# Layer norm of the next sequence moved one slot earlier and onto ScalarE and GpSimd in a self-attention stage

## The edit

The third V group is made whole in slot 3, the layer norm's transposes move from slot 5 to slot 4, its scale and shift from DVE to ACT, its low part from DVE to POOL, its statistics from slot 2 to slot 1 and, with the normalisation, to a place ahead of `lo(1)`. POOL's weight split is cut into four pieces: one each in slots 0, 1, 3 and 4, or four in slots 6 and 7 in a stage's first sequence. These, the statistics' power, the bias and the low part now stand between the two `over_sum` of a slot.

```diff
-A_V = {0: (0, 1), 1: (1, 0), 2: (1, 1), 3: (2, 0), 4: (2, 1), 5: (3, None), 7: (0, 0)}
-A_LN, A_LN_USE = 5, 6
+A_V = {0: (0, 1), 1: (1, 0), 2: (1, 1), 3: (2, None), 5: (3, None), 7: (0, 0)}
+A_LN, A_LN_USE = 4, 5
...
+A_PIECES = {0: (0,), 1: (1,), 3: (2,), 4: (3,)}
+A_PIECES_FIRST = {6: (0, 1), 7: (2, 3)}
...
+        def ln_raw_act(act, st, use):
+            act.wait_ge(v_full, use)
+            gb = pk[:, (st - 1) * 4:st * 4] if st else pn[:, :]
+            for c in range(2):
+                act.activation(htr[:, c, :], vb[:, c * S:(c + 1) * S], ACT.Identity, bias=gb[:, 2 + c:3 + c],
+                               scale=gb[:, c:c + 1]).then_inc((v_hi, v_free)[c], 1)
...
+        def split_piece(pool, reg, dst, before, i):
...
+            if i % 2 == 0:
...
+                pool.tensor_tensor(hi, src, ones[:, :].to_broadcast([P, 512]), ALU.mult).then_inc(w_hi, 1)
+                return
+            pool.wait_ge(w_hi, n * 2 + half_ + 1)
+            last = pool.tensor_tensor(lo, src, f(hi), ALU.subtract)
...
 a_slot_act:                 (after exp(0), before hi(1))
+            if new and s == A_LN:
+                ln_raw_act(act, 1 if mode == "last" else 0, a.vuses + A_LN_USE)
...
 a_slot_dve:
+            if new:
+                inverse(0)
             if s == 2 and mode != "first":
                 residual(dve, a_op, a.pairs, a_xr, b - 1, a.biases)
-            if new:
-                inverse(0)
...
+            if new and s == 1:
+                ln_stats(dve, following(b, mode), a.lns + 1)
+            if new and s == 3:
+                ln_apply(dve, following(b, mode), a.lns + 1)
             if at(1):
                 lo(1)
                 add(1, 0)
-            if new and s == A_LN:
-                ln_raw(dve, 1 if mode == "last" else 0, a.vuses + A_LN_USE, vb, v_full, v_hi, v_free)
...
-            if new and s == 2:
-                ln_stats(dve, following(b, mode), a.lns + 1)
-            if new and s == 3:
-                ln_apply(dve, following(b, mode), a.lns + 1)
...
-            if new and s == 6:
-                ln_lo(dve, a.lns + 1)
...
 a_slot_pool:
             if new:
                 over_sum(0)
+                for i in (A_PIECES_FIRST if mode == "first" else A_PIECES).get(s, ()):
+                    split_piece(pool, W1, b * CH, l * PER_LAYER + b + NA_HIGH + NA_LOW, i)
+                if s == 2:
+                    ln_rstd(pool, a.lns + 1)
+                if s == 5:
...
+                    add_bias(pool, b, 0)
+                if s == 6:
+                    ln_lo(pool, a.lns + 1)
                 over_sum(1)
...
-            if new and s == 2:
-                ln_rstd(pool, a.lns + 1)
-            if new and s in (6, 7):
-                split_half(pool, W1, b * CH, l * PER_LAYER + b + NA_HIGH + NA_LOW, s - 6)
-            if new and s == 4:
...
-                add_bias(pool, b, 0)
```

More of the change, by code:

```diff
@@ L49 @@
 LAYER_USES = 2 * QK_USES + B
-A_V = {0: (0, 1), 1: (1, 0), 2: (1, 1), 3: (2, 0), 4: (2, 1), 5: (3, None), 7: (0, 0)}
-A_VNTH = {0: 1, 1: 2, 2: 3, 3: 4, 4: 5, 5: 7, 7: 8}
-A_LN, A_LN_USE = 5, 6
-A_V_DONE = [1, 3, 5, 7]
-A_VUSES = 8
+A_V = {0: (0, 1), 1: (1, 0), 2: (1, 1), 3: (2, None), 5: (3, None), 7: (0, 0)}
+A_VNTH = {0: 1, 1: 2, 2: 3, 3: 4, 5: 6, 7: 7}
+A_LN, A_LN_USE = 4, 5
+A_V_DONE = [1, 3, 4, 6]
+A_VUSES = 7
 B_VUSES = 5
@@ L275, in xs @@
             return xres[:, bass.ds(b, 1), :, :].rearrange("p o q c -> p (o q) c")
+        vb = pv[1]
         def ln_stats(dve, b, n):
@@ L321, in ln_hi, with ln_lo @@
             act.activation(hTh[:, :, :], htr[:, :, :], ACT.Copy).then_inc(ln_hh, 1)
-        def ln_lo(dve, n):
-            dve.wait_ge(ln_hh, n + 1)
-            dve.tensor_tensor(hTl[:, :, :], htr[:, :, :], f(hTh[:, :, :]), ALU.subtract).then_inc(ln_hT, 1)
+        def ln_lo(eng, n):
+            eng.wait_ge(ln_hh, n + 1)
+            eng.tensor_tensor(hTl[:, :, :], htr[:, :, :], f(hTh[:, :, :]), ALU.subtract).then_inc(ln_hT, 1)
         def first_dst(k):
@@ L342, in split_half @@
             pool.tensor_tensor(hi, src, ones[:, :].to_broadcast([P, 512]), ALU.mult).then_inc(w_hi, 1)
+            pool.wait_ge(w_hi, n * 2 + half_ + 1)
+            last = pool.tensor_tensor(lo, src, f(hi), ALU.subtract)
+            if half_:
+                last.then_inc(w_lo, 1)
+        def split_piece(pool, reg, dst, before, i):
+            n, half_ = before + i // 4, i // 2 % 2
+            src = staged[:, half_ * 512:(half_ + 1) * 512]
+            if isinstance(dst, int):
+                hi, lo = (w[:, dst + half_ * 512:dst + half_ * 512 + 512] for w in reg)
+            else:
+                hi, lo = (w[:, bass.ds(dst + half_ * 512, 512)] for w in reg)
+            if i % 2 == 0:
+                if half_ == 0:
+                    pool.wait_ge(stg_in, (n - 2) * 16)
+                pool.tensor_tensor(hi, src, ones[:, :].to_broadcast([P, 512]), ALU.mult).then_inc(w_hi, 1)
+                return
             pool.wait_ge(w_hi, n * 2 + half_ + 1)
@@ L391, in a_qk_dve @@
                 .then_inc(pj_free, 1)
-        vb = pv[1]
         def a_v_pe(pe, v, use, ln):
@@ L533, in a_slot_act @@
                 exp(0)
+            if mode == "first" and s == 2:
+                act.wait_ge(par_in, a.l * 32 + 32)
+                act.wait_ge(pn_in, a.l * 16 + 16)
+            if new and s == A_LN:
+                ln_raw_act(act, 1 if mode == "last" else 0, a.vuses + A_LN_USE)
             if at(1):
@@ L592, in a_slot_dve @@
                 top(1)
+            if new:
+                inverse(0)
             if s == 2 and mode != "first":
                 residual(dve, a_op, a.pairs, a_xr, b - 1, a.biases)
-            if new:
-                inverse(0)
+            if mode == "first" and s == 1:
+                dve.wait_ge(x_rest, 16)
+            if new and s == 1:
+                ln_stats(dve, following(b, mode), a.lns + 1)
+            if new and s == 3:
+                ln_apply(dve, following(b, mode), a.lns + 1)
             if at(1):
@@ L607, in a_slot_dve @@
                 inverse(1)
-            if mode == "first" and s == 2:
-                dve.wait_ge(x_rest, 16)
-                dve.wait_ge(par_in, a.l * 32 + 32)
-            if new and s == 2:
-                ln_stats(dve, following(b, mode), a.lns + 1)
-            if new and s == 3:
-                ln_apply(dve, following(b, mode), a.lns + 1)
             if new and s in A_V and not (s == 7 and mode == "last"):
                 a_v_dve(dve, A_V[s], a.vuses + A_VNTH[s])
-            if new and s == 6:
-                ln_lo(dve, a.lns + 1)
             if at(1):
@@ L661, in a_slot_pool @@
                 over_sum(0)
+                for i in (A_PIECES_FIRST if mode == "first" else A_PIECES).get(s, ()):
[3 more added lines that the diff above has]
+                if s == 5:
+                    if mode == "first":
+                        pool.wait_ge(par_in, a.l * 32 + 32)
+                    pool.wait_ge(ln_nm, a.lns + 1)
+                    add_bias(pool, b, 0)
+                if s == 6:
+                    ln_lo(pool, a.lns + 1)
                 over_sum(1)
@@ L668, in a_slot_pool @@
                 pair_lo(pool, a_oh, a_ol, g + 1, (s - 1) % 2)
-            if new and s == 2:
-                ln_rstd(pool, a.lns + 1)
-            if new and s in (6, 7):
-                split_half(pool, W1, b * CH, l * PER_LAYER + b + NA_HIGH + NA_LOW, s - 6)
-            if new and s == 4:
-                if mode == "first":
-                    pool.wait_ge(par_in, a.l * 32 + 32)
-                pool.wait_ge(ln_nm, a.lns + 1)
-                add_bias(pool, b, 0)
         BQ, BK, BV, BO = 0, 2 * CH, 4 * CH, 6 * CH
```

## The program it belongs to

```python
for i in range(4):
    h = _ln(x, ln1_g[i], ln1_b[i])
    q, k, v = jnp.split(h @ w_qkv[i], 3, axis=-1)        # 16 heads of 64
    x = _mha(_heads(q), _heads(k), _heads(v)) @ w_sa_o[i] + b_sa_o[i] + x
    h = _ln(x, ln2_g[i], ln2_b[i])
    k, v = jnp.split(context @ w_kv[i], 2, axis=-1)
    x = _mha(_heads(h @ w_q[i]), _heads(k), _heads(v)) @ w_ca_o[i] + b_ca_o[i] + x
    h = _ln(x, ln3_g[i], ln3_b[i])
    x = gelu(h @ w_ff1[i] + b_ff1[i]) @ w_ff2[i] + b_ff2[i] + x
```

## The kernel as it stood

| | before |
|---|---|
| time, median of 3 runs | 3536.37 us (3535.82 to 3541.88) |
| profiled execution, time | 3535.95 us |
| its span in the trace | 3534.1 us |
| PE busy in the span | 3240.2 us (92%) |
| DVE / ACT / POOL busy | 2702.2 / 2422.4 / 2162.6 us (76 / 69 / 61%) |
| mean granted TensorE clock | 0.978 of full speed |
| one sequence of self-attention (162.05 to 215.00 us): length | 52.95 us |
| in it, PE / DVE / ACT / POOL busy | 48.79 / 42.58 / 38.92 / 34.34 us |
| granted clock in it | 1.00 |

### Its profile

How to read it: one execution, slowest core, us unless ns; L and a number is a source line. 1 busy time by engine, 2 the same in 40 slices (tenths; PEclk the granted TensorE clock), 3 DMA queues, 4 the chain that set the end, 5 groups by cost and what they waited for, 6 DMA issues and landing times.

```text
span 3534.1 us, 88016 instructions
## 1 busy us (share of the span) xinstructions
PE 3240.2 (92%) x26618; PEld 3048.4 (86%) x26618; DVE 2702.2 (76%) x6732; ACT 2422.4 (69%) x8311; POOL 2162.6 (61%) x2686
## 2 busy tenths in 40 slices
PE   7999999988899989999899989999899999999888
PEld 6888889988788889988788879999788888998877
DVE  6887878866788768865777868886688787886677
ACT  6777778845677768853777768873577776884455
POOL 6666667765666657765666656766566665766311
PEclk9999999999999989999999999999999998999999
DMA  2000000000000000000000000000100000000100
GB/s 96 7 12 12 7 19 18 12 7 24 19 6 12 12 13 18 12 13 6 31 12 6 12 13 19 14 17 1 33 10 12 8 11 19 18 12 13 67 13 12
DMA packets 20723, 59.73 MB, mean 17 GB/s; under 512 B 3120, under 2 KB 7216, under 8 KB 20528
## 3 DMA queue, kind: packets, MB, share of 16 engines
q1 hardware_dynamic: 18656, 55.75, 4.7%
q10 hardware_dynamic: 1872, 1.62, 0.2%
HBM read 55.26 MB, written 2.10 MB: 16 GB/s over the span
## 4 chain that ended last, share of the span: by engine, by line
PE 57%; DVE 15%; issue 13%; ACT 8%; POOL 6%; DMA 0%; POOLq 0%; DVEq 0%; ACTq 0%; SPq 0%
PE pj L228 5%; PE sc L473 5%; PE pt L458 4%; PE pj L229 4%; PE pj L230 4%; PE po L228 3%; PE po L229 3%; PE po L230 3%; PE sc L228 3%; PE pv L448 3%; PE sc L230 2%; PE sc L229 2%; POOL prob L654 2%; PE pt L757 2%; PE pv L449 2%
## 5 line engine op out<-in xcount | busy, mean ns | idle before, releaser
L654 POOL TENSOR_TENSOR prob<-prob,rsum 128x512 f32<-128x512 f32 x512 | 546.7, 1071 | 485.5 <-DVE rsum L570 485.5
L526 ACT ACTIVATE prob<-sc,nmax 128x256 f32<-128x256 f32 x1024 | 478.3, 477 | 255.5 <-DVE nmax L565 255.3
L574 DVE TENSOR_TENSOR ptl<-pt,pth 128x512 fp32r<-128x512 f32 x512 | 353.8, 691 | 139.2 <-ACT pth L514 130.9
L565 DVE TENSOR_REDUCE nmax<-sc 128x2 f32<-128x512 f32 x512 | 350.7, 686 | 88.4 <-PE sc L473 76.6
L643 POOL TENSOR_TENSOR otl<-otr,oth 128x256 fp32r<-128x256 f32 x512 | 376.5, 735 | 40.2
L638 POOL TENSOR_TENSOR oth<-otr,ones 128x256 fp32r<-128x256 f32 x512 | 314.0, 613 | 135.8 <-DVE otr L582 123.4
L514 ACT ACTIVATE pth<-pt 128x512 fp32r<-128x512 f32 x512 | 306.4, 598 | 131.8 <-PE pt L458 123.9
L458 PE MATMUL pt<-ident,prob 128*128 128x128 f32 x2048 | 312.4, 275 | 62.7 <-POOL prob L654 40.3
L902 POOL TENSOR_TENSOR prob<-prob,rsum 128x308 f32<-128x308 f32 x256 | 179.0, 699 | 303.8 <-DVE rsum L852 303.8
L448 PE MATMUL pv<-pth,vhl 128*128 128x256 f32 x1024 | 297.7, 313 | 49.2 <-DVE otr L582 26.1
L835 ACT ACTIVATE prob<-sc,nmax 128x77 f32<-128x77 f32 x1024 | 319.1, 324 | 19.8 <-DVE nmax L863 13.7
(11 more groups left out here) (236 smaller groups left out, 13042.1 us busy)
## 6 DMA issues: line engine op xcount, KB each, us to landing
staged<-in_wts SPq DMA_DIRECT2D x83, 512.0 KB, 3.3
landed<-in_wts SPq DMA_DIRECT2D x11, 512.0 KB, 6.4
out_y<-otr SPq DMA_DIRECT2D x8, 256.0 KB, 2.1
xres<-in_x SPq DMA_DIRECT2D x1, 1792.0 KB, 12.1
brow<-in_rows ACTq DMA_DIRECT2D x4, 384.0 KB, 3.9
prob<-in_wts SPq DMA_DIRECT2D x2, 512.0 KB, 3.7
prob<-in_ctx_t SPq DMA_DIRECT2D x1, 312.0 KB, 5.7
brow<-in_ctx_t SPq DMA_DIRECT2D x1, 312.0 KB, 6.3
```

The costliest lines, as they stand in the source:

```text
L526: last = act.activation(prob[:, j, q * S:(q + 1) * S], sc[j][:, q * S:(q + 1) * S], ACT.Exp, bias=nmax[:, j, q:q + 1], accum_out=psums[:, ...
L565: dve.tensor_reduce(nmax[:, j, 0:2], sc[j][:, :].rearrange("p (q k) -> p q k", q=2), AX.X, ALU.max, negate=True).then_inc(a_mx, 1)
L574: dve.tensor_tensor(ptl[:, j, :], pt[j][:, :], f(pth[:, j, :]), ALU.subtract).then_inc(a_pl, 1)
L654: pool.tensor_tensor(v, v, rsum[:, j, 0:2].unsqueeze(2).to_broadcast([P, 2, S]), ALU.mult).then_inc(a_nm, 1)
```

## Expected

PE was taken to bound self-attention, busy 48.79 of 52.95 us a sequence. Waits of 46 and 25 us going make 71 us, less 19 us of new delays: 52 us won, giving 3484 us, range 3448 to 3528 us.

## On the chip

Faster: a run takes 2.5% less time than it did.

The kernel after takes 3449.51 us (median of 4 runs, 3448.89 to 3450.51) against 3536.55 us for the kernel before on the same chip, a ratio of 0.9751 with a 95% interval of 0.9734 to 0.9768: 87.0 us less. Its profiled execution took 3450.51 us, with a span of 3448.7 us, at a mean granted clock of 0.979 (before: 0.978).

A forecast was written before the change was run, and what follows sets the result against it.

The forecast's parts named there:

- the two causes: Self-attention: V's slot-5 matmuls waiting for scale and shift, transposes waiting for POOL's probabilities; 46 and 25 us counted as gone.
- PE bounds self-attention: Self-attention: PE busy 48.79 of 52.95 us a sequence, so only some of 4.2 us can be won; no PE work removed.
- The 46 us wait for scale and shift: Slot 5: V's matmuls wait 1.4 us in each of 32 sequences; all 46 us taken as gone.
- 25 of the 40 us for POOL's probabilities: Mostly slot 7: products queue behind the weight split; it leaves slots 6 and 7 except in 4 first sequences.
- New delays: POOL's second product, ACT's second high part and DVE's low part come later; charged 0.6 us a sequence, 19 us.
- The strongest way to a slower kernel: Slots 1, 3, 4, 6: late ACT, DVE, POOL deliveries cost 77 us against 71 won; chance of over 0.2% slower 0.09.
- The rival explanation: Experiments' rival, self-attention: time came from 1.9 us a sequence less DVE work and its new order; no chance given.

## Looking back

### Why the prediction was right, and what it missed

The prediction said 3484 us with a range of 3448 to 3528 us and "faster". The kernel took 3449.51 us: the direction and the two causes were right, the gain was 87 us where 52 was forecast, and the time lies 1.5 us inside the range. The sum came near in idle time because two of its terms were both too small, and it missed most of the rest because it had no term for a change of PE's busy time.

The main cause of the measured outcome is that PE's two longest waits in self-attention went: V's matmuls for the layer norm's scale and shift, and the transposes for POOL's probabilities. Cutting POOL's weight split into four pieces and moving them out of slots 6 and 7, alone, gave 37.3 us (3500.22 us). Moving the layer norm's transposes to slot 4 and the whole third V group to slot 3, alone, gave 31.0 us (3506.50 us). Both together gave 64.0 us (3472.80 us), so they are separate costs. Scale and shift on ACT instead of DVE bring another 13.1 us, shown by putting them back alone (3462.63 us). By the length of one sequence (53.00 us before, 50.35 us after, 51.03 us with the two moves only, 0.39 us more than after with the scale and shift back on DVE) these three make 1.97 + 0.39 = 2.36 of 2.65 us. The low part on POOL makes 0.05 us of it. The remaining 0.24 us, some 8 us in 32 sequences, is what is left for the earlier statistics and normalisation and the changed order on DVE and POOL. The traces fit that: with the two moves only, the layer norm's transposes wait 8.4 us for V's low part on DVE, 0.3 us in each sequence, and this wait is gone in the kernel after even with the scale and shift put back on DVE. Which of these edits removes it was not tried alone.

Point by point:

- *PE bounds self-attention, and at most its 4.2 us of idle time a sequence can be won.* It held loosely. Idle time fell from 4.16 to 2.02 us (53.00 - 48.84 and 50.35 - 48.33), but PE's busy time also fell, by 0.51 us, with the same matmuls. The sum had no term for that, since it took PE's busy time as fixed, and this is the step that failed: 0.51 x 32 = 16 us in self-attention. Over the whole span busy time fell by 26.2 us (3240.2 to 3214.0); where the other 10 us lie is not settled. The timeline shows where it can come from. In this stretch of the kernel after,

```profile
204.44 0.28 PE L233 MATMUL po<-w0h,otl 128*128 128x256 f32 x1
205.46 0.35 PE L477 MATMUL pv<-pth,vhl 128*128 128x256 f32 x1 [0.74 <-DVE otr L616]
205.65 0.28 PE L478 MATMUL pv<-ptl,vhl 128*128 128x256 f32 x1
205.77 0.28 PE L477 MATMUL pv<-pth,vhl 128*128 128x256 f32 x1
```

  a matmul is recorded for 0.28 us (the profile models where it ends) but the next starts 0.12 us after it, so in a stream each costs 0.12 us. Ahead of this wait the last one is recorded for 0.16 us more than that, and behind it the first lasts 0.35 us and its successor comes after 0.19 us, 0.07 us more. So this wait costs 0.23 us beyond its length, booked as busy. One sequence has six listed waits of PE before and four after; an estimate of 2 x 0.23 = 0.46 us meets most of the 0.51 us. It is no fixed price of a wait, though: with only the slots changed a sequence has seven waits, yet PE is busy for 48.67 us, 0.17 us less than before. No run isolates the restart, so this cause is argued and not shown. The Trainium skill, in "TensorE: Matmul & The Clock Gate", sections "Single matmul latency" and "Back-to-back issue gap", puts a single bf16 matmul of 256 columns at (398 + 256) / 2.4 = 272 ns and the isolated gap between two at 256 / 2.4 + 2.5 = 109 ns; an estimate from the two is that a restart costs the difference, 0.16 us. The trace's 0.28 us agrees, as far as a modelled end can, and its 0.12 us is a tenth above the page's gap.
- *The 46 us wait for scale and shift goes.* It went to zero. But the prediction took all 46 us as won, and with the slots changed alone 40.0 us came back elsewhere: 20.3 us as waits for the output sum, 11.2 us for the low part of queries and keys, 8.5 us for V's. The move still won 31.0 us, because it also took away 18.4 us of waiting for the probabilities' low part, which the sum did not have.
- *25 of the 40 us for POOL's probabilities go.* 33.9 us went (40.3 to 6.4). With the weight split alone moved it was 28.0 us. (The wait for the probabilities' low part on DVE fell from 22.6 to 1.3 us; most of that belongs to the slots, as just said.) The part left behind in the few first sequences was overrated.
- *New delays cost 0.6 us a sequence, 19 us.* They exist, in another place than was said. Between the two products on POOL the piece did next to no harm: with the weight split alone moved, the wait of PE that grew most was the one for the low part of the pair's output on POOL, from 14.0 to 17.2 us. The largest new delay shows as the output sum's wait, 26.1 to 51.4 us, or 0.8 us a sequence. It comes with the new slot: with only the slots changed, and scale and shift still on DVE, it is already 46.4 us. Scale and shift on ACT add the last 4.9 us (46.5 us with them put back on DVE). The chain of waits through slot 4 of the kernel after (start us, us) goes through the moved scale and shift:

```profile
201.12 0.69 DVE nmax L599
...
202.21 0.65 ACT prob L555 x3
202.86 0.92 ACT norm L328 x2
203.78 0.50 ACT pth L543
204.28 0.02 issue
204.30 0.45 DVE ptl L608
...
204.91 0.42 DVE otr L616
205.32 0.14 issue
205.46 0.35 PE pv L477
```

  The exponential, scale and shift, and the second high part stand in one queue on ACT, and PE waits 0.74 us at its end. It is still cheaper than on DVE, where this wait is 0.64 us and the scores wait 0.4 us besides. In net idle time the estimate was close: 52 us forecast, 293.9 - 234.7 = 59.2 us measured over the span (3534.1 - 3240.2 and 3448.7 - 3214.0). That is in part luck. The three waits that shrank gave 46.3 + 33.9 + 21.3 = 101.5 us where 71 were counted, and the waits that grew took 43.4 us where 19 were charged: 30.5 us too little on one side and 24.4 us on the other.
- *The strongest way to a slower kernel, 0.6 us of late deliveries in each of four slots, 77 us.* The waits that grew are those for the output sum by 25.3 us, the residual sum by 5.6 us, the projections' wait for the layer norm's low part, nearly all of it outside self-attention, by 6.2 us and some small ones; together 43.4 us, against 101.5 us won.

The rival explanation, that the gain came from DVE's lighter load, falls: with the two moves alone DVE was busy for 42.48 us a sequence against 42.57 us before, and 64 of the 87 us were there. Giving its 0.98 us of scale and shift back to it cost 0.39 us, giving its 0.67 us of low part back 0.05 us.

### What to carry to other kernels

Where PE bounds the loop and waits at more than one fixed place, do not take PE's busy time as fixed: it fell here by 0.51 us a sequence with the same matmuls, and around one wait 0.23 us beyond the wait's length were booked as busy. So count the waits as well as their sum. An in-order engine's long optional work belongs between two operations that anyway wait for somebody else, cut to the length of that gap: the same weight split cost PE 28 us of waiting in one block behind the pair's output and 3 us in four pieces. A value that clears a shared bank should be produced a slot before the bank's next user; expect then that much of the wait comes back at other places (here 40.0 us of the 68.0 us that went with the new slots), and look which operation now stands ahead of what PE needs next.

### What the runs showed of the hardware

- Mean granted clock and time move together between these runs of one kernel: with only the slots changed it took 3496.51 us at a mean granted clock of 0.981 and 3506.44 to 3507.81 us at 0.976 to 0.977. In the windows of self-attention the clock was 1.00, so the length of one sequence separates kernels more finely than their times do.
- The layer norm's low part, a subtraction of two 128x512 tensors, took 1.27 us on POOL and 0.67 us on DVE in the same slot. The Trainium skill, "GPSIMD Engine Reference", section "Engine selection", gives GpSimd about twice the time of VectorE for elementwise operations with two inputs; the trace, at 1.9, agrees. Yet moving it there lengthened nothing: a sequence is 50.35 us with it on POOL and 50.40 us with it on DVE.
- Scale and shift of two 128x256 blocks from PSUM took 0.98 us on DVE and 1.02 us on ACT: the engine made no difference to the operation, only to the queue it stood in.
